# Making q and k of the local layers token by token instead of feature by feature

## The edit

A tile is now 128 tokens by all 512 features: the tokens are the stationary operand and the weights the moving one, so the rotation by half a head is a reading order of VectorE (`[:, :, ::-1, :]`) and the twin matmul goes. VectorE sums the squares by a reduction over each head; ScalarE takes the square root of each tile's eight sums per token, VectorE the reciprocal, and GpSimd multiplies the four k tiles of a slot by them (`unit_keys`). TensorE then transposes each finished tile by four 128x128 transposes (`turned`) and ScalarE copies the bank to where the waves read (`laid`). `norm_sums`, the steps `nr` and `nb`, and the power on GpSimd go; k tiles are made before q tiles. The tables of cosines and sines with the scales are made once at the start and kept for both layers.

```diff
--- before.py
+++ after.py
-    def norms(d, u):
-        return [("nr", d, u)] + [("nb", d, u, f) for f in range(4)]
-
...
-    for d in range(DEPTH):
-        n = norms(d, 0)
-        lp[d][1] = {3: n[0:1], 4: n[1:3], 6: n[3:5]}
...
-        lw[d].update(zip(((2, 1), (3, 0), (3, 1), (4, 0), (4, 1)), ([st] for st in norms(d, 1))))
...
+                for d in range(DEPTH):
+                    for i, (t, n) in enumerate((("xa", "qs"), ("xb", "qsr"), ("xai", "ks"), ("xbi", "ksr"))):
+                        step(nc.vector.tensor_tensor(tab[:, d, i, :, :], K(t).rearrange("p (t e) -> p t e", t=NT),
+                                                     V_(f"{n}{d}").unsqueeze(1).to_broadcast([128, NT, LD]), ALU.mult))
...
-                        elif kind == "nr":
-                            pe.wait_ge(f_rn, a[0] * SLOTS + u + 1)
-                            r = to_rows(o, u, 16)
-                        elif kind == "nb":
-                            read(pe, "nr", a[0], u)
-                            r = mm(o[:, :], SEL("n")[0:48, a[2] * 128:(a[2] + 1) * 128], rows[u][0:48, :],
-                                   start=True, stop=True)
...
+                        def turned(d, u, i):
+
+                            m = item(d, u, i)
+                            if tile_of(i)[0] == "k":
+                                pe.wait_ge(f_kn, (d * SLOTS + u) * NT + i + 1)
+                            else:
+                                pe.wait_ge(f_ad, m + 1)
+                            if m % 16 >= 2:
+                                pe.wait_ge(f_ev, m - 1)
+                            for f in range(4):
+                                r = nc.tensor.transpose(bank[4 + m % 2][:, f * 128:(f + 1) * 128],
+                                                        xs[m % 4][:, f * 128:(f + 1) * 128], ident)
+                            r.then_inc(f_tr, 1)
+
                         for u in slots:
                             pe.wait_ge(sh_ready[u], 2 * d + 1)
...
                             for i in range(8):
-                                j = (d * SLOTS + u) * 8 + i
-                                n, f = ("q", "k")[i // 4], i % 4
-                                if u or i >= 2:
-                                    pe.wait_ge(f_cp, j - 1)
-                                    pe.wait_ge(f_t2, j - 1)
-                                for w, dst, s in ((n, bank[2 * (i % 2)], f_main), (n + "r", bank[2 * (i % 2) + 1], f_rot)):
-                                    mm(dst[:, :], FW(w, d)[:, f * 128:(f + 1) * 128], SH[u][:, :], start=True, stop=True) \
-                                        .then_inc(s, 1)
-                                if i >= 2:
-                                    norm_sums(d, u, i - 2)
+                                m = item(d, u, i)
+                                n, t = tile_of(i)
+                                if m % 16 >= 3:
+                                    pe.wait_ge(f_sin, m - 2)
+                                mm(bank[m % 16 % 3][:, :], SH[u][:, t * 128:(t + 1) * 128], FW(n, d),
+                                   start=True, stop=True).then_inc(f_main, 1)
                                 if i % 2:
                                     t = i // 2
                                     k = (d * SLOTS + u) * NT + t
                                     if u or t:
                                         pe.wait_ge(f_vc, k)
-                                    mm(bank[5][:, :], SH[u][:, t * 128:(t + 1) * 128], FW("v", d),
+                                    mm(bank[3][:, :], SH[u][:, t * 128:(t + 1) * 128], FW("v", d),
                                        start=True, stop=True).then_inc(f_v, 1)
                                 for st in lp_steps[d][u].get(i, []):
                                     step(*st)
-                            if u == 0:
-                                norm_sums(d, u, 6)
...
                             lo = 0 if t else 64
-                            if w < 2:
-                                pe.wait_ge(f_cp, (d + 1) * SLOTS * 8 - 1 + w)
-                                pe.wait_ge(f_t2, (d + 1) * SLOTS * 8 - 1 + w)
+                            if w == 0:
+                                pe.wait_ge(f_sin, item(d, 1, 8))
+                            if w == 1:
+                                pe.wait_ge(f_vc, (d + 1) * SLOTS * NT)
                             if w % 8 == 0:
-                                pe.wait_ge(f_tt, (d * SLOTS + w // 8 + 1) * 8)
-                                for f in range(4):
-                                    read(pe, "nb", d, u, f)
+                                pe.wait_ge(f_ev, item(d, u, 8))
...
                             else:
-                                pe.wait_ge(f_n2, (d + 1) * SLOTS)
-                                pe.wait_ge(f_vc, (d + 1) * SLOTS * NT)
+                                pe.wait_ge(f_ev, item(d, 1, 8))
...
+                        turned(d, 1, 5)
                         scores(0)
-                        norm_sums(d, 1, 6)
+                        turned(d, 1, 6)
                         scores(1)
-                        norm_sums(d, 1, 7)
+                        turned(d, 1, 7)
...
-                    def norm_sums(d, u, i):
-
-                        pe.wait_ge(f_sq, (d * SLOTS + u) * 8 + i + 1)
-                        if u and i == 0:
-                            pe.wait_ge(f_n2, d * SLOTS + 1)
-                        for t in range(NT):
-                            a = (t * 8 + i) * 2
-                            r = mm(bank[4][:, a:a + 2], sqr[i % 3][:, t * 128:(t + 1) * 128], K("blk2"),
-                                   start=True, stop=True)
-                        r.then_inc(f_stat, 1)
...
+                        def norms(u, i):
+
+                            m = item(d, u, i)
+                            n, t = tile_of(i)
+                            a = nrm[:, u, n == "q", t, :]
+                            act.wait_ge(f_ss, m + 1)
+                            fn(a, a, ACT.Sqrt).then_inc(f_rt, 1)
+
+                        def laid(u, i):
+
+                            m = item(d, u, i)
+                            n, t = tile_of(i)
+                            act.wait_ge(f_tr, m + 1)
+                            a = 4 * (n == "k")
+                            fn(qk[u][:, a:a + 4, t * 128:(t + 1) * 128],
+                               bank[4 + m % 2][:, :].rearrange("p (f t) -> p f t", f=4), ACT.Copy).then_inc(f_ev, 1)
+
                         for u in slots:
                             for i in range(8):
-                                j = (d * SLOTS + u) * 8 + i
-                                act.wait_ge(f_main, j + 1)
-                                if u or i >= 2:
-                                    act.wait_ge(f_t1, j - 1)
-                                fn(qs[i % 2], bank[2 * (i % 2)][:, :], ACT.Copy).then_inc(f_cp, 1)
-                                act.wait_ge(f_cp, j + 1)
-                                if u or i >= 3:
-                                    act.wait_ge(f_stat, j if i < 3 else j - 2)
-                                fn(sqr[i % 3], qs[i % 2], ACT.Square).then_inc(f_sq, 1)
+                                m = item(d, u, i)
+                                act.wait_ge(f_main, m + 1)
+                                if m % 16 >= 2:
+                                    act.wait_ge(f_cos, m - 1)
+                                    act.wait_ge(f_ss, m - 1)
+                                fn(raw2[m % 2], bank[m % 16 % 3][:, :], ACT.Copy).then_inc(f_cp, 1)
+                                act.wait_ge(f_cp, m + 1)
+                                fn(sqr[m % 2], raw2[m % 2], ACT.Square).then_inc(f_sq, 1)
+                                if u or i:
+                                    norms(*divmod(8 * u + i - 1, 8))
                                 if i % 2:
                                     t = i // 2
                                     act.wait_ge(f_v, (d * SLOTS + u) * NT + t + 1)
-                                    fn(vv[u][:, t, :], bank[5][:, :], ACT.Copy).then_inc(f_vc, 1)
-                                if u and i == 0:
-                                    act.wait_ge(f_n2, d * SLOTS + 1)
-                                    fn(st128[:, 0, 0:64], st128[:, 0, 0:64], ACT.Sqrt).then_inc(f_sd, 1)
+                                    fn(vv[u][:, t, :], bank[3][:, :], ACT.Copy).then_inc(f_vc, 1)
+                                if u or i >= 4:
+                                    laid(*divmod(8 * u + i - 4, 8))
                                 for st in lp_steps[d][u].get(i, []):
                                     step(*st)
+                        norms(1, 7)
+                        for i in range(4, 8):
+                            laid(1, i)
...
-                        for i, (t, s) in enumerate((("xa", "qs"), ("xb", "qsr"), ("xai", "ks"), ("xbi", "ksr"))):
```

(158 more changed lines are left out.)

13 lines of the change are left out of this document (3 added, 10 removed).

## The computation

```python
# x: (8, 512, 128) tokens in this program; 8 heads of 64, window 64; two layers
def _layer(x, wqkv, qs, ksc, wo, lg, lb, w1, b1, w2, b2):
    h = shift_token(x)
    q, k, v = split(h @ wqkv)                    # each 512 wide, then 8 heads of 64
    q = q / clip(norm(q), 1e-12) * qs            # per token and head
    k = k / clip(norm(k), 1e-12) * ksc
    q = q * cos * scale + rotate_half(q) * sin * scale
    k = k * cos / scale + rotate_half(k) * sin / scale
    o = local_attention(8 * q, k, v)             # each window of 64 and the window before it
    x = x + o @ wo
    h = layernorm(shift_token(x)) * lg + lb
    a, g = split(h @ w1 + b1)
    return x + (a * gelu(g)) @ w2 + b2
```

## The kernel as it stood

| what | value |
|---|---|
| median of the runs | 3329.16 us |
| profiled execution, its time | 3320.65 us |
| profiled execution, its span | 3319.0 us |
| TensorE matmul busy | 2788.1 us, 84% |
| VectorE busy | 1756.3 us, 53% |
| ScalarE busy | 1588.5 us, 48% |
| GpSimd busy | 426.5 us, 13% |
| mean granted TensorE clock | 0.894 of full speed |

### Its profile

How to read it: one execution, slowest core, us unless ns; L and a number is a source line. 1 busy time by engine, 2 the same in 40 slices (tenths; PEclk the granted TensorE clock), 3 DMA queues, 4 the chain that set the end, 5 groups by cost and what they waited for, 6 DMA issues and landing times. The chain is left out here.

```text
span 3319.0 us, 38577 instructions
## 1 busy us (share of the span) xinstructions
PE 2788.1 (84%) x13278; PEld 1236.4 (37%) x13278; DVE 1756.3 (53%) x3745; ACT 1588.5 (48%) x3414; POOL 426.5 (13%) x323
## 2 busy tenths in 40 slices
PE   2889988888688998888878998887887899889797
PEld 1224323545322432454522342254542243225454
DVE  1843574545393358454558246654547535745363
ACT  0452265646354326564626333655553622655464
POOL 0101001212010110212100110030301011003120
PEclk9779988999887998999969898999997899878898
DMA  5200110000110011000011110000002001100000
GB/s 190 53 20 23 49 40 1 1 1 1 53 40 20 23 49 40 1 1 1 4 50 40 33 58 25 16 1 1 1 7 76 25 28 49 35 6 1 1 1 29
DMA packets 67485, 90.55 MB, mean 27 GB/s; under 512 B 10976, under 2 KB 45792, under 8 KB 66848
## 3 DMA queue, kind: packets, MB, share of 16 engines
q1 hardware_dynamic: 67280, 87.93, 8.6%
HBM read 58.15 MB, written 28.97 MB: 26 GB/s over the span
## 5 line engine op out<-in xcount | busy, mean ns | idle before, releaser
L1109 ACT ACTIVATE stage_memory<-banks 128x512 f32<-128x512 f32 x1024 | 543.9, 600 | 416.4 <-PE banks L806 413.6
L1389 DVE TENSOR_REDUCE mx<-banks 128x1 f32<-128x512 f32 x896 | 560.2, 683 | 129.5 <-PE banks L793 127.0
L806 PE MATMUL banks<-stage_memory 51*128 51x512 bf16 x1024 | 358.8, 445 | 48.6 <-ACT stage_memory L1109 42.4
L822 PE MATMUL banks<-stage_memory 128*16 128x512 f32 x2048 | 328.1, 719 | 74.7 <-ACT stage_memory L1123 74.3
L793 PE MATMUL banks<-stage_memory 48*128 48x512 bf16 x896 | 337.4, 458 | 42.9 <-DMA stage_memory<-scr_parts 20.9
L1131 ACT ACTIVATE stage_memory<-banks 128x512 f32<-128x512 f32 (+1 forms) x216 | 128.1, 595 | 417.8 <-PE banks L878 417.3
L1430 DVE TENSOR_TENSOR stage_memory<-stage_memory,banks 128x512 f32<-128x512 f32 (+1 forms) x216 | 147.5, 686 | 323.8 <-PE banks L885 317.9
L912 PE MATMUL banks<-SH,fw 128*128 128x512 f32 x512 | 259.3, 634 | 7.7 <-DVE SH L1381 4.3
L1182 ACT ACTIVATE stage_memory<-banks,lm,st 128x192 f32<-128x192 f32 (+1 forms) x512 | 248.7, 510 | 27.0 <-DVE lm L1491 26.9
L1550 POOL TENSOR_TENSOR rs<-ve,mhalf 128x4 f32<-128x4 f32 x49 | 49.2, 1007 | 1630.6 <-DVE ve L1253 1630.6
L866 PE MATMUL banks<-stage_memory,mw 128*128 128x512 f32 (+1 forms) x432 | 228.3, 610 | 18.1 <-DVE stage_memory L1430 18.1
(11 more groups left out here) (194 smaller groups left out, 4231.1 us busy)
## 6 DMA issues: line engine op xcount, KB each, us to landing
stage_memory<-scr_parts SPq DMA_DIRECT2D x256, 96.0 KB, 2.7
stage_memory<-scr_comb SPq DMA_DIRECT2D x64, 256.0 KB, 3.6
scr_parts<-stage_memory SPq DMA_DIRECT2D x34, 384.0 KB, 2.6
scr_parts<-stage_memory SPq DMA_DIRECT2D x34, 256.0 KB, 2.9
mw<-in_moe_w SPq DMA_DIRECT2D x1, 4900.0 KB, 20.5
scr_parts<-stage_memory SPq DMA_DIRECT2D x34, 128.0 KB, 2.8
fw<-in_ffn_w SPq DMA_DIRECT2D x1, 4138.0 KB, 29.8
stage_memory<-m SPq DMA_DIRECT2D x192, 4.0 KB
```

Source lines behind the costliest of these rows:

```text
L806: mm(bank[(3, 4, 6)[v % 3]][:, :], kst[rows_k, n, pair, t * 128:(t + 1) * 128], qst[rows_k, n, pair, :], start=True, stop=True).then_inc(s ...
L822: r = mm(bank[5][32 * hh:32 * hh + 16, :], vaug[u][:, t, GRP * g + hh, :], pt[(v + k) % PTB], start=(t == 0), stop=(t == NT - 1))
L1109: fn(pt[v % PTB], bank[(3, 4, 6)[v % 3]][:, :], ACT.Exp, scale=float(DH) ** -0.5) \
L1389: nc.vector.tensor_reduce(mx[n % 2][:, c:c + 1], bank[i % 3][:, :], axis=AX.X, op=ALU.max).then_inc(a_mx, 1)
```

## Forecast, written ahead of the run

TensorE was taken to bound the making of tiles before, VectorE after. About 7 + 12 + 2 = 21 us per turn, 84 us in four turns, gave 3245 us, 3190 to 3325 us in 8 of 10 cases.

## Timing with the edit

The kernel now needs 3.6% less time.

The kernel after took 3211.88 us, the median of 4 runs (3197.04 to 3226.29), beside 3333.09 us for the kernel before on the same chip (3318.12 to 3340.17): a ratio of 0.9641, 95% interval 0.9607 to 0.9675.

The account below looks back on a forecast made before the run.

Parts of the forecast that it names:

- TensorE bounds the making of the tiles before: Making of tiles in the kernel before: TensorE busy 53.07 of 58 us in layer 0, 63.62 of 71 in layer 1.
- VectorE becomes the limit: Making of tiles after the change: VectorE's passes take about 2.75 us per tile, 3.0 us with waits between engines.
- the addition: VectorE's addition in each tile, beside GpSimd: put at 0.97 us.
- the maximum and the reciprocal: VectorE's small maxima and reciprocals in each tile: estimated at 0.4 us.
- GpSimd's two passes: GpSimd on the k tiles: two passes of 1.287 us, 2.6 us, coming near VectorE's time.
- The tiles gain 7 us in layer 0 and 12 us in layer 1 per turn: Making of tiles: 51 us against 58 in layer 0, about 59 against 71 in layer 1.
- The waves gain 3 us per layer from the steps of the key norms: Waves: the steps for the norms of k leave them, estimated at 3 us per layer.
- the tail gives 2 back: The longer tail of add, transpose and copy: gives some 2 us back.
- The other side: Tile chain in order holds each tile to about 4.5 us: 19 us more per turn, about 3405 us; chance of slower 0.11.

## Afterwards

### Why the prediction was right in direction and range, and where its sum was off

The main cause of the 121 us (3333.09 to 3211.88 us) has two parts: TensorE, which was the limit in the making of q and k, has less to do there, and the steps for the second slot's key norms, which held the first waves in order, are gone. The second part is shown by taking it alone: with these steps left out of the kernel before, it took 3286.89 us beside 3338.39 on the same chip (ratio 0.9855, some 48 us less), and waves 4 to 6 became as short as in the kernel after. The first part is shown in kind, and its size is only bounded: with the tile's matmul made twice and four small matmuls more per tile, and nothing else changed, the kernel after took 3331.82 us, and its tiles 104 us more than without. That this equals the kernel before on the same chip (3331.07 us) is a coincidence, as the four new transposes stand in it too.

- *TensorE bounds the making of the tiles before.* Right: in the second slot, which has few steps, it was busy 23.86 of 24.51 us. After, it is 18.57 of 25.04. (That the other engines were all busy about half of the time was loose for GpSimd: 21.55 of 58 us.)
- *VectorE becomes the limit, at 2.75 us of passes per tile.* Right: 23.62 of 25.04 us busy, and the five passes measured sum to 2.75 us. Two terms had other sizes and cancelled: the addition was put at 0.97 us and took 0.683, the maximum and the reciprocal at 0.4 us and took 0.726, as the maximum, not the addition, came to stand beside GpSimd's pass. GpSimd's two passes, put at 2.6 us, took 1.27 + 1.06 = 2.33.
- *The tiles gain 7 us in layer 0 and 12 us in layer 1 per turn.* Measured 5.9 and 8.9 us, 59 us in all against the 76 forecast. The gain lies in the first slot only (65 us), where steps share TensorE; the second slot is 6 us longer in all: its key tiles wait on GpSimd in turns (below), and its last tile's addition, transposes and copies now end ahead of the first exponential. How much of the gain is TensorE's time was bounded by two runs of the kernel after: with the tile's matmul made twice (0.94 us of TensorE per tile) the tiles took 10 us more in the profile, with the four small matmuls as well (1.89 us) 104 us more. The 1.26 us that the change took net lie between. As the second half cost far more than the first, a straight line is rough: it gives some 42 us in the tiles, and by the whole times of the same runs (38 and 119 us more) some 65 us; both are estimates. The rest was not told apart. The tables of cosines and sines, which the kernel before made in each layer, are no part of it: in the two layers looked at they took VectorE 1.68 us and ended ahead of the first tile's copy. One run took work from TensorE in the kernel before, by leaving out the twin matmul; it was slower (3412.48 us beside 3331.07), at a granted clock of 0.74 and 0.68 in the two slots where the kernel before had 0.96 and 0.99, and with VectorE's product put behind ScalarE's copy, so it gives no price.
- *The waves gain 3 us per layer from the steps of the key norms, and the tail gives 2 back.* This is the term that was mis-sized. By the profile the stretch from the table load to wave 15 is 5.6 us shorter per layer, 45 us in all where the sum had 8. The run without the steps puts them at some 48 us, 6 us per layer instead of 3. With GpSimd's power for these norms cut from 10.5 to 1.0 us and the steps kept, the kernel before gained 20 us by the ratio, and waves 4 and 5 became 3.1 us shorter in all: the sum had no term for the wait on that power, which held VectorE, in order, ahead of the waves' own work. In the profile of the kernel before it is one line, a power of 10.52 us and VectorE's conversion 1.60 us late behind it. The tail did not take 2 us from the waves either: waves 0 to 3 come 1.5 us sooner per layer, and the second slot's tiles are 0.8 us longer. Waves 12 and 13 take 2.0 us more, at a lower granted clock.
- *The other side: the chain holds each tile to 4.5 us.* It did not come. The key tiles of the second slot come every 3.15 us, and there GpSimd and VectorE take turns: with VectorE's maximum on the sums of squares left out of the kernel after, they came every 2.7 to 3.1 us and the kernel took 3198.85 us, some 15 us less by the ratios.

So the sum was 84 us, where the two profiles differ by 110 us (and the medians by 121): 17 us too much in the tiles, 37 too little in the waves, and 6 us outside both. That the two errors run against each other is luck, and it brought the sum nearer than its parts.

### What to carry to other kernels

Where an engine is full in one stage, work taken from it pays only until the next engine is full; sum the passes of each engine per tile, and say which one is next. Price a step in an in-order queue by what it holds behind it, not by its own length: look for the line ahead of it that says whom it waited for. And check the granted clock before a run with less work on TensorE is read as a price.

### What the runs showed of the hardware

A small VectorE operation can take as long as GpSimd's: the maximum over 8 numbers per partition took 0.17 us alone and 1.26 us when it started just behind GpSimd's 1.27 us multiplication, while the reduction and the product out of a bank kept their 0.67 us beside GpSimd. The Trainium skill, page "SBUF — State Buffer", section "Who interferes with whom", says that VectorE and GpSimd share one pair of SBUF ports as an exclusive lock, that a `tensor_scalar` or an operation with two SBUF inputs can want it, and that a reduction does not on this chip. The trace agrees, with 1.26 us for the maximum (a `tensor_scalar`), 0.961 us in the mean for the addition of two SBUF tiles once the maximum was gone, and 0.678 us for the reduction.

Less work for TensorE came with a lower clock in one run. In the kernel before without the twin matmul, and with VectorE's product put behind ScalarE's copy for that, the clock was 0.68 in the second slot (0.99 before). There the matmul of a tile took 2.07 us in a stretch of 11.3 us at a granted clock of 0.50, in which TensorE was busy throughout, and 1.12 us in the 3.25 us after it, at 1.00. The slow stretch lies behind a wait of 3.23 us. The Trainium skill, page "TensorE: Matmul & The Clock Gate", section "What's actually happening", has two levels, 1.2 and 2.4 GHz. The trace agrees: the two lengths are roughly those of the levels.

The clock also moved where the work stayed the same. Waves 12 and 13 grew by 2.0 us per layer in the kernel after: in wave 12 of layer 0, second turn, 38 matmuls took 12.13 us at a clock of 0.86, TensorE busy for 7.94 us of it, and 10.87 us at 1.00 in the kernel before, busy for 6.68 us (the window of after first, then that of before). Less work for TensorE does not explain this: with all its work put back into the tiles of the kernel after the two waves took some 22 us per layer, as in the kernel after, and 20.1 us in the kernel before. What moved the clock there stays open.

```profile
1412.90:1425.03 12.13, 7.94 (x38) 4.39 (x36) 4.67 (x14) 4.31 (x14) 0.00 (x0) 0.86 0.00 0
```

```profile
1460.66:1471.53 10.87, 6.68 (x38) 3.63 (x36) 4.66 (x14) 4.30 (x14) 0.00 (x0) 1.00 0.00 0
```

GpSimd's power took 10.5 us for 128x64 and 1.0 us for 128x4, where its multiplication of 128x512 took 1.27 us.
